# A second raw buffer for the experts' weights, x split ahead of the weight pieces, and one slot fewer per layer

### What does this kernel compute?

```python
def layer(x, kv, cond, cond_w, cond_u, ffn):          # x: 4 x 512 x 512
    nf, nb = scan(exp(k) * v), scan(exp(k) * v, reverse=True)    # a = a * decay + ekv_t; likewise df, db of exp(k)
    num, den = nf + nb - ekv + euk * v, df + db - ek + euk
    base = sigmoid(x) * num / max(den, 1e-8) * (0.8 + 0.2 * tf)
    scores = router(base)                             # 2 of 8 experts, or 2 of 14
    w, idx = top2(scores)
    y = sum over the two: w_e * (silu(base @ W1[e]) * (base @ W3[e])) @ W2[e]      # 512 -> 352 -> 512
    shared = (silu(base @ sw1) * (base @ sw3)) @ sw2                                # inner size 704
    return x + y + shared
```

### What does the change do?

The tail of `xacc` (the tiles of x, idle during the slots) becomes a second raw buffer, so that the weights of two experts can lie in raw form; a third expert is loaded ahead, after the tiles of x have been stored, and later loads go by the same buffer number as the split weights. In each slot ScalarE and VectorE split the next slot's x ahead of the down piece and of the first up piece of the following slot; each weight piece moves one place on, so that the second up piece comes at the start of the slot that the expert begins with. The number of slots goes from 40 and 46 to 39 and 45, the largest number that the padding can need. Loop ends and waits are adapted.

```diff
-SLOTS = tuple(N * K // P + e for e in EXPERTS)
+SLOTS = tuple((N * K + (P - 1) * e) // P for e in EXPERTS)
...
-        xacc = sb("xacc", [P, NT, D])
+        xacc_raw = sb("xacc_raw", [P, NT * D + WC])
+        xacc = xacc_raw[:, 0:NT * D].rearrange("p (t d) -> p t d", t=NT)
+        raw = xacc_raw[:, NT * D:NT * D + WC]
+        RAW1 = NT * D - WC
...
# SyncE: load_ahead
-                    e = sp.value_load(chosen[0:1, ds(o + 2, 1)], min_val=0, max_val=EXPERTS[l] - 1)
+                    e = sp.value_load(chosen[0:1, ds(o + 3, 1)], min_val=0, max_val=EXPERTS[l] - 1)
+                    at = sp.value_load(tab[0:1, OTHER, ds(s, 1)], min_val=0, max_val=WC)
                     for p in pieces:
+                        lo, hi = PIECES[p]
                         sp.wait_ge(ex_lo[l], o * NP + (p + 2))
-                        load_w(l, e, p, ex_in[l])
+                        sp.wait_ge(ex_in[l][p], o * 16 + 32)
+                        sp.dma_start(xacc_raw[:, ds(at + (RAW1 + lo), hi - lo)],
+                                     wts[l][ds(e, 1), :, lo:hi].rearrange("e p n -> (e p) n")).then_inc(ex_in[l][p], 16)
...
# SyncE: before the slots
+                third = sp.value_load(chosen[0:1, 2:3], min_val=0, max_val=E - 1)
+                sp.wait_ge(acc_out, 16 * NT * (l + 1))
+                for p in range(NP):
+                    lo, hi = PIECES[p]
+                    sp.wait_ge(ex_in[l][p], 16)
+                    sp.dma_start(xacc_raw[:, RAW1 + lo:RAW1 + hi],
+                                 wts[l][ds(third, 1), :, lo:hi].rearrange("e p n -> (e p) n")).then_inc(ex_in[l][p], 16)
...
# ScalarE: slot
                     split_g(s + u0)
+                    split_w(l, s, UP_PIECES[1:], here)
+                    if up:
+                        silu(s + (u0 + 1), 1 - par)
+                    if ahead:
+                        split_slot(l, s + 2, par)
                     split_w(l, s, DOWN_PIECES, here)
                     if up:
-                        silu(s + (u0 + 1), 1 - par)
                         split_w(l, s + 1, UP_PIECES[:1], next_one)
-                    if ahead:
-                        split_slot(l, s + 2, par)
-                    if up:
-                        split_w(l, s + 1, UP_PIECES[1:], next_one)
                     copy_y(l, s, par, first)
 
-                split_w(l, 0, UP_PIECES, changed(0))
+                split_w(l, 0, UP_PIECES[:1], changed(0))
...
# VectorE: slot
                     split_g(s + u0)
-                    split_w(l, s, DOWN_PIECES, here)
+                    split_w(l, s, UP_PIECES[1:], here)
                     for part in mid:
                         wkv_part(n, first, q, part)
                     gate(s + (u0 + 1), 1 - par)
-                    split_w(l, s + 1, UP_PIECES[:1], next_one)
                     if not (isinstance(s, int) and s + 2 >= NS):
                         split_slot(l, s + 2, par)
-                    split_w(l, s + 1, UP_PIECES[1:], next_one)
+                    split_w(l, s, DOWN_PIECES, here)
+                    split_w(l, s + 1, UP_PIECES[:1], next_one)
                     for part in end:
                         wkv_part(n, first, q, part)
 
-                split_w(l, 0, UP_PIECES, changed(0))
+                split_w(l, 0, UP_PIECES[:1], changed(0))
```

More of the change, by code:

```diff
@@ L42 @@
 AHEAD_X = 4
-SLOT_UNITS = (NT * 2 + EXPERTS[0] - 4) // 4
+SLOT_UNITS = (SLOTS[0] - 3) // 4
 SLOT_ROUNDS = SLOT_UNITS // 2
@@ L69, in build @@
         acc_d = (x1_d, out)
-        xacc = sb("xacc", [P, NT, D])
+        xacc_raw = sb("xacc_raw", [P, NT * D + WC])
+        xacc = xacc_raw[:, 0:NT * D].rearrange("p (t d) -> p t d", t=NT)
+        raw = xacc_raw[:, NT * D:NT * D + WC]
+        RAW1 = NT * D - WC
         ratio = sb("ratio", [P, B, C, T])
-        raw = sb("raw", [P, WC])
         w_hi = sb("w_hi", [P, 2 * WC], f32r)
@@ L145, in build @@
         tabf = sb("tabf", [P, 6, SM])
-        chosen = sb("chosen", [P, EM + 2], i32)
+        chosen = sb("chosen", [P, EM + 3], i32)
         h1 = [ps(f"h1_{i}") for i in range(2)]
@@ L269, in _ @@
                     for p in range(NP):
-                        sp.wait_ge(ex_in[0][p], o * 16 + 32)
+                        sp.wait_ge(ex_in[0][p], o * 16 + 48)
                         load_w(l, E, p, dw_in)
@@ L431, in _ @@
             for p in range(NP):
-                pool.wait_ge(ex_in[LAYERS - 1][p], o * 16 + 32)
+                pool.wait_ge(ex_in[LAYERS - 1][p], o * 16 + 48)
                 pool.sem_inc(raw_landed, 1)
@@ L517, in split_w @@
                         act.sem_inc(act_on, 1)
-                        nc.scalar.activation(w_hi[:, ds(at + lo, hi - lo)], raw[:, lo:hi], ACT.Copy).then_inc(ex_hi[l], 1)
+                        nc.scalar.activation(w_hi[:, ds(at + lo, hi - lo)], xacc_raw[:, ds(at + (RAW1 + lo), hi - lo)], ACT.Copy).then_inc(ex_hi[l], 1)
             act.wait_ge(wkv_p_in, 48)
@@ L632, in _ @@
                     for k in range(4):
-                        slot(2 + 8 * SLOT_ROUNDS + k, k % 2)
+                        s = 2 + 8 * SLOT_ROUNDS + k
+                        slot(s, k % 2, up=s + 1 < NS, ahead=s + 2 < NS)
                         if k == 0:
@@ L639, in _ @@
                 if l:
-                    with act.Fori(done // 2, NS // 2 - 1) as i:
+                    rounds = (NS - 2 - done) // 2
+                    with act.Fori(0, rounds) as i:
                         for k in range(2):
-                            slot(i * 2 + k, k)
-                slot(NS - 2, 0, ahead=False)
-                slot(NS - 1, 1, up=False, ahead=False)
+                            slot(i * 2 + (done + k), k)
+                    done += 2 * rounds
+                for s in range(done, NS):
+                    slot(s, s % 2, up=s + 1 < NS, ahead=s + 2 < NS)
         @block.vector
@@ L750, in split_w @@
                         dve.wait_ge(ex_hi[l], o * NP + (p + 1))
-                        nc.vector.tensor_tensor(w_lo[:, ds(at + lo, hi - lo)], raw[:, lo:hi],
+                        nc.vector.tensor_tensor(w_lo[:, ds(at + lo, hi - lo)], xacc_raw[:, ds(at + (RAW1 + lo), hi - lo)],
                                                 w_hi[:, ds(at + lo, hi - lo)].bitcast(f32), ALU.subtract).then_inc(ex_lo[l], 1)
@@ L847, in place_tables @@
                 link(nc.vector.tensor_tensor_scan(filled[:, 0:E], ones[:, 0:E], counts[:, 0:E], 0.0, ALU.mult, ALU.add))
-                NO = EM + 2
+                NO = EM + 3
                 ro = rD[:, 0:NO * E].rearrange("p (s e) -> p s e", s=NO)
@@ L1058, in _ @@
                 else:
-                    rounds = NS // 2 - 2
+                    rounds = (NS - 4) // 2
                     with dve.Fori(0, rounds) as i:
@@ L1064, in _ @@
                     leave(rounds, 0)
-                slot(NS - 2, 0)
+                    for s in range(2 + 2 * rounds, NS - 1):
+                        slot(s, s % 2)
                 split_g(NS - 1 + u0)
-                split_w(l, NS - 1, DOWN_PIECES, changed(NS - 1))
+                split_w(l, NS - 1, (*UP_PIECES[1:], *DOWN_PIECES), changed(NS - 1))
         @block.tensor
@@ L1125, in transpose_slot @@
             def transpose_slot(l, s, at):
-                pe.wait_ge(xs_in[at], (s - at) * (16 // AHEAD_X) + (16 + 16 * (l * SLOTS[0] // AHEAD_X)))
+                pe.wait_ge(xs_in[at], (s - at) * (16 // AHEAD_X) + (16 + 16 * l * len(range(at, SLOTS[0], AHEAD_X))))
                 if isinstance(s, int) and s == 0:
```

### What does the profiler show before the change?

One profiled execution on the slowest core, in us unless ns is written; L12 is line 12 of the kernel. 1 busy time (PEld: TensorE's weight loads), 2 busy tenths in 40 slices (PEclk: granted clock), 3 DMA queues, 4 the chain that ended last, 5 costly groups with the idle time before them and its releaser, 6 DMA issues.

```text
span 1416.1 us, 21186 instructions
## 1 busy us (share of the span) xinstructions
PE 1097.3 (77%) x6029; PEld 995.9 (70%) x6030; DVE 884.3 (62%) x1051; ACT 519.7 (37%) x775; POOL 590.5 (42%) x412
## 2 busy tenths in 40 slices
PE   0078878878969798878826989997868799999761
PEld 0077777778858787767715889896768788998750
DVE  7979797984656756776773867664844534223551
ACT  3133333331143433444342433322134544334451
POOL 6746454540026656656551533210024344333442
PEclk9999888989979999989956999998989999999885
DMA  5311111101265534464635111011256757445763
GB/s 205 117 30 38 46 45 37 46 30 37 79 200 125 130 70 75 77 178 97 168 57 204 45 45 46 30 38 38 74 182 153 224 137 185 85 74 137 232 187 45
DMA packets 49426, 143.31 MB, mean 101 GB/s; under 512 B 7216, under 2 KB 7216, under 8 KB 49328
## 3 DMA queue, kind: packets, MB, share of 16 engines
q0 software_dynamic: 21824, 53.49, 19.1%
q1 hardware_dynamic: 27504, 88.73, 18.4%
HBM read 102.09 MB, written 40.11 MB: 100 GB/s over the span
## 4 chain that ended last, share of the span: by engine, by line
PE 48%; DVE 27%; issue 10%; DMA 6%; DVEq 4%; ACT 3%; POOL 1%; ACTq 1%; SPq 0%; POOLq 0%
PE h L1101 10%; PE h L1102 9%; PE h L1103 9%; DVE rec L699 5%; DVE bwd L687 4%; PE Y L1121 4%; PE Y L1117 4%; PE Y L1118 4%; DVE fwd L686 3%; DMA x_d<-yb,slot_i 3%; DMA out_x<-yb,slot_i 3%; PE LG L1089 2%; DVE w_lo L737 2%; PE XT L1092 2%; DVEq L746 2%
## 5 line engine op out<-in xcount | busy, mean ns | idle before, releaser
L1101 PE MATMUL h<-w_hi,xTh 128*128 128x352 f32 x1112 | 397.8, 358 | 69.6 <-DVE w_lo L751 31.8
L1102 PE MATMUL h<-w_lo,xTh 128*128 128x352 f32 x1112 | 383.4, 345 | 0.0
L1103 PE MATMUL h<-w_hi,xTl 128*128 128x352 f32 x1112 | 382.0, 344 | 0.0
L1101 PEld LDWEIGHTS h<-w_hi,xTh 128*128 128x128 f32 x1112 | 232.1, 209 | 81.2 <-issue 70.0
L1102 PEld LDWEIGHTS h<-w_lo,xTh 128*128 128x128 f32 x1112 | 231.5, 208 | 0.0
L1103 PEld LDWEIGHTS h<-w_hi,xTl 128*128 128x128 f32 x1112 | 229.9, 207 | 0.0
L758 DVE TENSOR_TENSOR g<-g,h 128x352 f32<-128x352 f32 x150 | 78.0, 520 | 193.7 <-PE h L1103 185.6
L385 POOL DMA_INDIRECT bTs<-base_d,slot_i x86 | 110.3, 1283 | 204.1 <-DVE slot_i L926 175.8
L732 DVE TENSOR_TENSOR gTl<-GT,gTh 128x384 fp32r<-128x384 f32 x150 | 83.4, 556 | 158.4 <-ACT gTh L478 157.4
L395 POOL DMA_INDIRECT out_x<-yb,slot_i x46 | 88.4, 1921 | 211.4 <-ACT yb L496 179.7
L1117 PE MATMUL Y<-w_hi,gTh 128*128 128x512 f32 x417 | 170.1, 408 | 4.1 <-ACT gTh L478 4.1
(11 more groups left out here) (163 smaller groups left out, 1669.5 us busy)
## 6 DMA issues: line engine op xcount, KB each, us to landing
raw<-in_wts SPq DMA_DIRECT2D x56, 704.0 KB, 5.1
raw<-in_wts SPq DMA_DIRECT2D x28, 768.0 KB, 6.7
kb<-in_kt POOLq DMA_DIRECT2D x32, 256.0 KB, 3.1
base_d<-yb SPq DMA_DIRECT2D x32, 256.0 KB, 2.0
xacc<-in_x SPq DMA_DIRECT2D x16, 256.0 KB, 6.6
x_d<-xacc SPq DMA_DIRECT2D x16, 256.0 KB, 2.0
xacc<-x_d SPq DMA_DIRECT2D x16, 256.0 KB, 9.3
out_x<-xacc SPq DMA_DIRECT2D x16, 256.0 KB, 2.0
```

The lines of the kernel that those rows point to most:

```text
L1101: nc.tensor.matmul(ps_[par][:, 0:F], hi, w_hi[:, at:at + F], start=(c == 0), stop=False)
L1102: nc.tensor.matmul(ps_[par][:, 0:F], hi, w_lo[:, at:at + F], start=False, stop=False)
L1103: last = nc.tensor.matmul(ps_[par][:, 0:F], lo, w_hi[:, at:at + F], start=False, stop=(c == C - 1))
```

### What were the times without the change?

| | before |
|---|---|
| time, median of 3 runs | 1417.88 us (1414.77 to 1419.14) |
| profiled execution: its time, its span | 1417.81 us, 1416.1 us |
| busy: PE, VectorE (DVE), ScalarE (ACT), GpSimd (POOL) | 77%, 62%, 37%, 42% |
| shares of the chain that ended last, by engine | PE 48%, DVE 27%, issue 10%, DMA 6% |
| weight splits in the slots on DVE (L751, `w_lo`) | 60, 1782 ns each on average |
| weight splits in the slots on ACT (L518, `w_hi`) | 60, 1415 ns each on average |
| first layer's slots, about 400 to 672 us: PE, DVE busy | 228.44 of 272 us, 181.19 us |
| second layer's slots, 1041 to 1364 us: PE, DVE busy | 286.11 of 323 us, 134.26 us |

### Faster or slower?

New time over old: 1.0108, so slower.

The changed kernel takes 1431.87 us (median; 1431.28 to 1436.81) against 1416.39 us for the kernel before measured beside it: a ratio of 1.0108, 95% interval 1.0080 to 1.0135. The prediction was 1424 us, slower, with a range from 1402 to 1440 us. The profiled execution of the changed kernel took 1436.81 us, 5 us over the median, so its trace shows a difference of 19.0 us in the span.

A forecast was written before the change was run, and what follows sets the result against it. TensorE was taken as the limit in the slots, above all in the second layer, until the expert changes, where it waits for splits of weights or x. Terms -10.8 - 9 + 23 + 3 = +6 us gave 1424 us, range 1402 to 1440.

The forecast's parts named there:

- At a one-slot expert TensorE waits about 5.5 us in place of 2.9, nine times: +23 us, and +3 us where two such experts follow each other: At one-slot experts, the second up piece comes after the gT copy: nine waits 2.6 us longer, 23 us; pile-up 3 us.
- One empty slot fewer in each layer: -10.8 us: At each layer's end, one empty slot in the chain of scatters goes, 5.39 us each: 10.8 us saved for both.
- Splitting x ahead of the weight pieces saves 0.8 us at each of eleven changes after longer experts: -9 us: At eleven changes after longer experts, 0.8 us of a 1.24 us average wait for x is saved: 9 us.
- The second raw buffer saves nothing, and so costs nothing in the sum: In the slots, hardly any split was seen waiting for a transfer, so the second raw buffer itself should save nothing.
- Sum +6 us: Whole kernel: -10.8 - 9 + 23 + 3 = +6 us, 1424 us; chance of slower 0.47.
- What was put on the new order: In the slots: 23 us and 3 us lost at one-slot experts, 9 us saved on waits for x, +17 us.

### Why was the prediction right in sign and too small in size?

The main cause of the slowdown is the new place of the second up piece at experts that fill a single slot. ScalarE and VectorE work in program order, and the piece now stands behind the copy of gT in the slot in which TensorE already needs it. TensorE's nine waits for split weights grew from 31.8 to 56.0 us, and with the new order alone the kernel took 1434.87 us, 17.9 us more than the kernel before. With the old order put back into the changed kernel, and the second buffer and the smaller number of slots kept, it took 1404.49 us. That the loss hangs on such experts was shown with other routers that left three of them: there the same change made the kernel 14.1 us faster, about what the smaller number of slots gives by itself.

The queues' part in this agrees with the Trainium skill, "PSUM — Partial Sum Buffer", section "Engine vs sequencer instructions", which calls the queues of ScalarE and VectorE strict FIFO. The trace shows what that does here: the copy of gT started at 1104.62 us, the weight piece behind it at 1105.39 us, and TensorE had been idle for 5.61 us when it went on at 1108.80 us.

Step by step:

- *At a one-slot expert TensorE waits about 5.5 us in place of 2.9, nine times: +23 us, and +3 us where two such experts follow each other.* Right. The wait that was worked out measured 5.61 us; the two that follow another one measured 7.85 and 7.16 us. All nine together rose by 24.2 us.
- *One empty slot fewer in each layer: -10.8 us.* Right in mechanism, a little small. The smaller number of slots alone gave -15.7 us. The two chains of scatters behind the slots were 5.3 and 6.6 us shorter, 11.9 us; 3.6 us lie in the first layer's slots and weren't forecast or explained.
- *Splitting x ahead of the weight pieces saves 0.8 us at each of eleven changes after longer experts: -9 us.* Not seen as such. There are nine such changes: two of the twenty sets of splits are for an expert behind the last one, which isn't there. The waits for x fell by 17.7 us over the span, but those for the gate rose by 8.8 us, since the second up piece now stands ahead of the gate; and with few one-slot experts the whole change gave no more than the slots alone. It did pay when only longer experts took the new order: the second layer's slots then took 312.9 us against 325.5 with the smaller number of slots alone.
- *The second raw buffer saves nothing, and so costs nothing in the sum.* Right with the old order, where it changed the time from 1401.28 to 1404.49 us within the noise. Missed under the new one: side by side, the changed kernel took 1432.67 us and the same kernel with one buffer 1423.58 us, 9.1 us less.
- *Sum +6 us; measured +15.5 us.* What was put on the new order, +23 +3 -9 = +17 us, is close to what the new order alone measured, 17.9 us; in part by luck, since the stages behind the slots of the two layers, for which nothing was forecast, hold 3.4 and 1.0 us of it. With the smaller number of slots as well, on one buffer, the kernel took 1423.58 us, 7.6 us over the kernel before beside it (6 us forecast). The mis-sized term is the second raw buffer: nothing was counted for it, and it cost 9.1 us once the order was new.

That cost shows up as TensorE's clock. In the second layer's slots TensorE was busy 288.62 us before and 296.05 us after the change with the same work, at a granted clock of 0.94 and 0.90. With the new order alone, whose waits for weights are just as long (43.6 against 44.0 us in seven), it was busy 288.11 us. So the 7.4 us of slower work come with the buffer and the order together, and not from the longer waits alone.

On that clock, the Trainium skill, "TensorE: Matmul & The Clock Gate", section "HAM oscillation — how this bites in real kernels", describes a kernel whose TensorE waits for each next piece of data, starts each piece at the lower clock and pays for that on top of the waits. The trace agrees that work behind a long wait starts slowly: behind the wait of 5.61 us the up matmuls start 0.29 us apart until 1113.92 us, then 0.16 us apart, the lower and the upper of the clock's two levels, 1.2 and 2.4 GHz. But so it was in the kernel before, behind the wait of 2.90 us, from 1111.82 to 1115.32 us.

What stays open: why the second raw buffer lowers the granted clock under the new order. The waits for weights are almost equal (44.2 and 43.4 us in seven), those for the gate are a little longer (1.16 against 0.88 us at one change), and the stretch behind ran at 0.77 against 1.00; but in another execution of the changed kernel a stretch behind a wait of 1.13 us ran at 1.00. That one causes the other wasn't shown. Nor do I know what shortens the first layer's slots when there is one slot less.

The better version: the old order for one-slot experts, the new one for longer ones, one raw buffer, the smaller number of slots, and neither splits nor loads for the expert behind the last one took 1392.51 us against 1416.00 us for the kernel before.

### What carries over to other kernels?

When work is moved within an in-order queue, check the shortest case, not the usual one: here nine of the eighteen changes of expert came after one slot, and the same order that helps after two or more slots doubles their wait. A wait that goes away at one place may come up at the next one in the queue, so read the sum of all waits of a stage. And measure parts of a change both alone and together: here the second buffer cost nothing clear with the old order (1401.28 to 1404.49 us) and 9.1 us with the new one.

### What did the runs show of the hardware that was not expected?

TensorE's clock came out differently behind waits that are nearly alike. With two raw buffers, behind waits of 1.16 us for the gate and 0.52 us for x, TensorE did 35 matmuls in 7.5 us at a granted clock of 0.77; with one buffer, behind 0.88 and 0.51 us, it did 45 at 1.00. In two executions of the changed kernel itself, waits of 1.12 and 0.52 us were followed by 35 matmuls at 0.77, waits of 1.13 and 0.51 us by 45 at 1.00. Over a stage of 343 to 353 us the two kernels differ by 8.4 us of busy time. And waits for weights that grew from 22.2 to 43.6 us in that stage, with one buffer, added no busy time at all (288.62 and 288.11 us). So the length of the waits alone did not tell what the clock would cost; the granted clock and the busy time of the stage did. No cause was isolated.
